# Windowed attention on one core: main scores as 32x128 tiles, small products and small scores in rounds of eight squares

## The chip, the cores and the metric

The kernel runs on one core of a Trainium2 chip. The metric is the device time of one execution in microseconds, median of three runs. A core has a TensorE (matrix products, results in PSUM), a VectorE, a ScalarE and a GpSimd engine (POOL in the rows), each with its own instruction stream; they wait for each other through semaphores. SyncE (SP) issues most DMAs.

## The reference, cut to what matters

Eight images of 256 channels and 96x96 pixels go through one layer. The part that the change touches is the windowed attention: each image is cut into windows of 12x12 pixels, and each window has 8 heads of 32 channels.

```
B, C, H, W = (8, 256, 96, 96)
HEADS, WS = (8, 12)
HD = C // HEADS
SCALE = HD ** (-0.5)
L = WS * WS
...
win = xh.reshape(B, H // WS, WS, W // WS, WS, C).transpose(0, 1, 3, 2, 4, 5).reshape(-1, L, C)
qkv = (win @ qkv_w.T + qkv_b).reshape(-1, L, 3, HEADS, HD).transpose(2, 0, 3, 1, 4)
q, k, v = (qkv[0], qkv[1], qkv[2])
attn = jnp.einsum('bhld,bhmd->bhlm', q, k) * SCALE
bias = rpb_table[REL_IDX].reshape(L, L, HEADS).transpose(2, 0, 1)
attn = jax.nn.softmax(attn + bias[None], axis=-1)
out = jnp.einsum('bhlm,bhmd->bhld', attn, v).transpose(0, 2, 1, 3).reshape(-1, L, C)
out = out @ proj_w.T + proj_b
```

Around it stand a noise mask made from a cosine transform, a 3x3 convolution by channel that is added to the attention's output, a gated cosine transform of the sum, a 1x1 convolution with batch norm, and a GELU.

## The kernel before

The program first makes the noise masks of all images. Then it goes through the images; each has an attention part of 64 steps, written out one after the other, and then the transforms and the 1x1 convolution. At the end the batch norm and the GELU run over a scratch copy of the result.

A step G of the attention handles two neighbouring windows (v = 0, 1) and four heads (j = 0 to 3, one half of the channels, hg = G % 2). Eight steps make a strip, which is one row of eight windows; T = G % 8 is the step's place in its strip, and an image has strips 0 to 7. Two steps in a row share a pair of windows P = G // 2. A window has L = 144 pixels, which is more than the 128 partitions of a tile, so the scores of a head are computed in two parts: the main scores for 128 of the queries, and the small scores (`psF`) for the 16 others, of all four heads and both windows in one tile. The softmax weights are then transposed on TensorE and multiplied with V, again in a main part over 128 keys (`attend`) and a small part over the 16 other keys (`attend_few`), which adds to the same PSUM banks `psO`.

In step G each engine works at another depth of the pipeline, in an order written by hand:

- TensorE, `step(G)`: a piece of Q of a later pair, transposes of step G's weights (line 1288) in two halves, with one unit of the output projection of the strip before between them (`project`, T = 1 to 6, from strip 1 on), side transposes (1293, 1294), a piece of K, the turning of projected rows (`turn`, line 1346, T = 2 to 7, from strip 1 on), a piece of V, the main products with V, the small products with V, then `score(Y)` for Y = G + 3, and `few_transposes(G + 1)`, which makes the small keys' transposes for the next step.
- VectorE: `scores_out` adds the bias and takes the extreme of each of nine score tiles (line 926), copies side transposes (941, 944), adds the projection (`z_sum`, 992), and does five steps of the 3x3 convolution (960, 974, 979); the last strip has more of them per step.
- ScalarE: `o_out(G - 1)` moves the result of the products with V out of PSUM (666), then nine exps (650), in groups of 2, 3 and 4, between which it evicts the transposes (660), the Q piece (634, 637), and after the exps the K piece (640), the turned rows (`zt_out`, 674) and the V piece (627, 629).
- GpSimd scales the weights by the reciprocal row sums (503, 507, 510) and copies the windows of later pairs (489 to 493).

The scores of head j and window v lie in bank j of PSUM, `psS[j][v]`. `psF`, the side transposes and the turned rows share bank 4. Before `score(Y)` TensorE waits in one place, `wait_apart`, for the turned rows of this step to be evicted (`zt_out`), for the projection's bank (`z_done`) and for the K piece that `score(Y)` reads, which is made in the same step (`taken(("k", ...))`). The semaphore `scores` tells VectorE that the scores are there; `av` tells ScalarE that the products with V are complete. VectorE's `scores_out` also waits for `few_ps`, which the last of the `few_transposes` sets.

All products are fp32. One product of the program shows as two loads and two products in the trace, so that the 40 products of `score` are 80 records.

Of the kernel before, what the change touches and what calls it, by code (L numbers as in the profile page):

```python
# [27 lines left out]
L = WS * WS  # L28
# [41 lines left out]
def build(nc, a, out, B):  # L70
# [7 lines left out]
    with ExitStack() as ctx:  # L78
# [144 lines left out]
        def wait_apart(eng, *waits):  # L223


            values = [v if isinstance(v, int) else eng.snap(v) for _, v in waits]
            for value in values:
                eng.compute_val(value)
            eng.wait_ge(S["consts_in"], 16 * NCONST)
            for (which, _), value in zip(waits, values):  # L230
                eng.wait_ge(which, value)
# [8 lines left out]
        def few_row(j):  # L240

            return 32 * (HG - 1 - j)
# [903 lines left out]
        def _(pe):  # L1146
            def mmul(o, l, r, start=True, stop=True):
                return nc.tensor.matmul(o, l, r, start=start, stop=stop)  # L1148
# [79 lines left out]
            def attention(b):  # L1228
# [24 lines left out]
                def taken(m):  # L1253

                    return S["piece_out"], b * NPIECE + number[m]

                def made_out(m):

                    pe.wait_ge(*taken(m))
# [6 lines left out]

                    pe.wait_ge(*read(X, n))

                def score(X):

                    hg = X % 2
                    for v in range(2):
                        for j in range(HG):
                            at = few_row(j)
                            mmul(psF[at:at + 32], q_sb[32 * j:32 * j + 32, hg, 2 * L + 32 * v:2 * L + 32 * v + 32],
                                 k_sb[32 * j:32 * j + 32, hg, L * v:L * v + L], start=v == 0, stop=v == 1)
                    for v in range(2):
                        for j in range(HG):
                            for c in range(HG - 1, -1, -1):
                                last = mmul(psS[j][v][32 * c:32 * c + 32],  # L1280
                                            q_sb[32 * j:32 * j + 32, hg, L * v + 32 * c:L * v + 32 * c + 32],
                                            k_sb[32 * j:32 * j + 32, hg, L * v:L * v + L])
                    last.then_inc(S["scores"], 1)

                def transposes(G, v):

# [27 lines left out]
                            mmul(psO[v][32 * j:32 * j + 32], v_sb[P % 2][:, ch:ch + 32], pt[:, v, j, :],  # L1314
                                 start=True, stop=False)

                def attend_few(G):

                    P, hg = G // 2, G % 2
                    for v in range(2):  # L1320
                        at = 2 * C + CT * HD * v + HD * hg
                        for j in range(HG):
                            few = slice(32 * j, 32 * j + 32)
                            last = mmul(psO[v][few], v_sb[P % 2][few, at:at + HD], ptf[few, :],
                                        start=False, stop=True)
                    last.then_inc(S["av"], 1)

                def project(m, u, bank, strip_at):

# [20 lines left out]
                def opening(between, freed):  # L1350

                    between[0]()
                    piece(("q", 0, 0), 0)
                    between[1]()
                    piece(("k", 0, 0), 1)
                    between[2]()
                    piece(("q", 1, 0), 5)
                    wait_apart(pe, (S["q_pad"], b + 1), taken(("k", 0, 0)))
                    score(0)
                    freed()  # L1360
                    piece(("k", 1, 0), 6)
                    piece(("v", 0, 0), 7)
                    made_out(("q", 1, 0))
                    piece(("q", 0, 1), 5)
                    wait_apart(pe, taken(("k", 1, 0)), read(0, LC))
                    score(1)
                    piece(("k", 0, 1), 6)
                    made_out(("v", 0, 0))
                    piece(("v", 1, 0), 7)
                    wait_apart(pe, taken(("k", 0, 1)), read(1, LC))  # L1370
                    score(2)
                    few_transposes(0)

                def step(G):

                    s, T = G // NT, G % NT
                    m = b * NS + s - 1
                    made = pieces_of(G)
                    X = G + 2 if G + 2 < NG64 else None
                    Y = G + 3 if G + 3 < NG64 else None  # L1380
                    projected = project_at(T) if s else None
                    turned = turn_at(T) if s else None

                    for i in made[:1]:
                        for x in pieces_of(G - 1):
                            if x[0] == "v":
                                made_out(x)
                        piece(i, bank_of(i))
                    pe.wait_ge(S["norm_done"], b * (3 * NG64) + 3 * G + 3)
                    if G:  # L1390
                        pe.wait_ge(S["o_out"], b * NG64 + G)
                    transposes(G, 0)
                    if projected is not None:
                        if X is not None:
                            chunks_read(X, 2)
                        elif projected:
                            pe.wait_ge(S["z_done"], m * NU + projected)
                        project(m, projected, psRow, s - 1)
                    pe.wait_ge(S["pt_a"], b * (2 * NG64) + 2 * G + 1)
                    transposes(G, 1)  # L1400
                    if X is not None:
                        chunks_read(X, LC)
                    if G:
                        pe.wait_ge(S["pt_d"], b * (2 * NG64) + 2 * G)
                    side_transposes(G)
                    for i in made[1:2]:
                        piece(i, bank_of(i))
                    if turned is not None:
                        pe.wait_ge(S["pt_d"], b * (2 * NG64) + 2 * G + 2)
                        turn(m, turned, psTurn, s - 1)  # L1410
                    for i in made[2:]:
                        made_out(made[0])
                        piece(i, bank_of(i))
                    attend(G)
                    attend_few(G)
                    free = [(S["zt_out"], m * NU + turned + 2)] if turned is not None else []
                    if Y is not None and projected is not None:
                        free.append((S["z_done"], m * NU + projected + 1))
                    if Y is not None:
                        free.append(taken(("k", Y % 2, Y // 2)))  # L1420
                    if free:
                        wait_apart(pe, *free)
                    if Y is not None:
                        score(Y)
                    if G + 1 < NG64:
                        few_transposes(G + 1)

                def rows():

# [163 lines left out]
```

## Time and profile before

| what | value |
|---|---|
| median of the runs | 7872.96 us (three runs, 7866.91 to 7875.8) |
| profiled execution | 7864.25 us, its span 7862.7 us |
| granted clock of TensorE, mean | 0.965 |
| TensorE products busy | 7125.1 us |
| VectorE busy | 4789.3 us |
| ScalarE busy | 5120.4 us |

The profile is of one execution; busy times of TensorE products are modelled from their starts, so that a busy TensorE can still be waiting for its next load. The waits and the order of starts in the timeline tell more. "PEld" is TensorE's loading of the stationary operand, and `128*32` ahead of a shape gives the rows and columns of the array that a tile uses.

### The profile page before, as it was taken

The page shows a single profiled execution, that of the slowest core. Times are in us where ns is not written, and L with a number is a line of the kernel's source. Part 1 is how long each engine was busy: PE and PEld are TensorE (multiplying, and loading weights), DVE is VectorE, ACT ScalarE, POOL GpSimd, SP SyncE. Part 2 cuts the span into 40 slices and gives each one's busy share as a digit, 9 for nine tenths or more (in the row PEclk, how much of TensorE's full clock was granted, in tenths as well). Part 3 has the DMA queues.
Part 4 walks back from the last instruction along what each step waited for, and adds up shares of the span by engine and source line. Part 5 has one row for each costly group of instructions (what it writes and reads, how often), then busy time and mean ns, then how long its engine had stood idle before and what let it go on. Part 6 is the DMA issues. An engine that isn't in the chain of part 4 may idle for free.

```text
span 7862.7 us, 278400 instructions
## 1 busy us (share of the span) xinstructions
PE 7125.1 (91%) x101938; PEld 5635.5 (72%) x101938; DVE 4789.3 (61%) x16580; ACT 5120.4 (65%) x16972; POOL 2482.0 (32%) x3894
## 2 busy tenths in 40 slices
PE   9999899999999999999999999999999999999910
PEld 8999577777777777777777777777777777777700
DVE  4555577457754776477746775577547764777400
ACT  5555688548764886477746775588648864886444
POOL 1111344324431443144323443244314431443200
PEclk9999999999999999999999999999999999999955
DMA  7554010020103100301021100201031003000299
GB/s 129 98 98 91 19 33 25 30 91 32 33 19 101 33 25 29 97 26 33 31 63 52 33 25 31 95 26 33 19 101 33 29 24 97 27 32 17 75 386 405
DMA packets 406440, 525.98 MB, mean 67 GB/s; under 512 B 252768, under 2 KB 355648, under 8 KB 388800
## 3 DMA queue, kind: packets, MB, share of 16 engines
q1 hardware_dynamic: 388864, 431.63, 18.8%
q0 software_dynamic: 16320, 77.56, 2.5%
q8 instruction: 793, 12.99, 0.7%
q14 instruction: 463, 3.79, 0.2%
HBM read 357.18 MB, written 151.95 MB: 65 GB/s over the span
## 4 chain that ended last, share of the span: by engine, by line
PE 82%; ACT 6%; DMA 4%; DVE 4%; issue 3%; SPq 0%; ACTq 0%; DVEq 0%; POOL 0%; POOLq 0%
PE ps L1148 74%; PE ps L1288 5%; ACT work L650 3%; DMA AH<-y_scratch 3%; DVE work L926 2%; PE ps L1346 2%; DMA out<-AH 2%; ACT work L660 1%; PE ps L1294 1%; PE ps L1293 1%; DVE xs L979 0%; ACT work L640 0%; DVE work L1053 0%; ACT AH L674 0%; DVE work L979 0%
## 5 line engine op out<-in xcount | busy, mean ns | idle before, releaser
L650 ACT ACTIVATE work<-work 128x144 f32<-128x144 f32 x4608 | 1854.6, 410 | 779.4 <-DVE work L926 779.4
L1148 PE MATMUL ps<-work 32*32 32x144 f32 (+2 forms) x57478 | 1453.9, 289 | 57.9 <-issue 23.5
L979 DVE SCALAR_TENSOR_TENSOR work<-xs,lw,work 128x570 f32<-128x570 f32 (+1 forms) x1920 | 1446.7, 807 | 0.0
L926 DVE CUSTOM_DVE_ANT_0 work<-ps,negbias 128x144 f32<-128x144 f32 x4608 | 1092.7, 305 | 498.6 <-PE ps L1148 496.7
L1148 PEld LDWEIGHTS ps<-work 32*32 32x32 f32 (+1 forms) x57478 | 1085.9, 104 | 377.1 <-issue 341.6
L503 POOL TENSOR_TENSOR work<-work 128x128 f32<-128x128 f32 x512 | 209.1, 408 | 3312.7 <-DVE work L934 3312.7
L1148 PE MATMUL ps<-work,wqkv 128*128 128x288 f32 x4096 | 1227.1, 422 | 28.1 <-issue 26.6
L510 POOL TENSOR_TENSOR work<-work 128x1152 f32<-128x1152 f32 x512 | 1086.9, 2123 | 0.0
L650 ACT ACTIVATION_READ_ACCUMULATOR work<-work 128x1 f32 x4608 | 893.1, 194 | 0.0
L1148 PEld LDWEIGHTS ps<-work,wqkv 128*128 128x128 f32 x4096 | 705.9, 192 | 169.2 <-issue 39.0
L1148 PE MATMUL ps<-dct,AH 96*96 96x97 f32 (+1 forms) x7168 | 781.2, 261 | 9.7 <-ACT AH L570 9.2
L1148 PEld LDWEIGHTS ps<-inv,work 96*96 96x96 f32 (+1 forms) x5632 | 630.4, 173 | 207.5 <-issue 161.0
L1288 PEld LDWEIGHTS ps<-eye,work 128*128 128x128 f32 x4096 | 498.5, 141 | 362.7 <-ACT work L660 170.5
L1148 PEld LDWEIGHTS ps<-dct,AH 96*96 96x96 f32 (+1 forms) x7168 | 737.5, 178 | 20.1 <-ACT AH L570 11.8
L1288 PE MATMUL ps<-eye,work 128*128 128x128 f32 x4096 | 630.7, 277 | 131.0 <-ACT work L660 123.8
L543 POOL TENSOR_TENSOR work<-work 96x384 f32<-96x384 f32 x512 | 421.1, 822 | 920.7 <-DVE work L1047 920.7
L660 ACT ACTIVATE work<-ps 128x512 f32<-128x512 f32 x1024 | 613.7, 599 | 115.6 <-PE ps L1288 113.0
L1148 PE MATMUL ps<-wqkv,work 128*32 128x64 f32 (+1 forms) x6144 | 633.5, 279 | 0.0
L1148 PE MATMUL ps<-inv,work 96*96 96x96 f32 (+1 forms) x5632 | 627.8, 256 | 0.0
L1148 PE MATMUL ps<-AH,work 128*128 128x384 f32 (+2 forms) x2188 | 608.3, 514 | 9.2 <-DVE work L883 4.7
L1047 DVE TENSOR_SCALAR work<-ps 96x384 uint32<-96x384 uint32 x512 | 283.7, 554 | 521.2 <-PE ps L1148 521.2
L779 ACT ACTIVATE AH<-ps 128x768 f32<-128x768 f32 x192 | 155.6, 810 | 662.0 <-PE ps L1148 662.0
(145 smaller groups left out, 10903.3 us busy)
## 6 DMA issues: line engine op xcount, KB each, us to landing
work<-in_x SPq DMA_DIRECT2D x128, 576.0 KB, 5.3
xs<-in_x SPq DMA_DIRECT2D x64, 1152.0 KB, 5.7
AH<-in_x SPq DMA_DIRECT2D x192, 384.0 KB, 3.4
y_scratch<-AH SPq DMA_DIRECT2D x192, 384.0 KB, 2.5
AH<-y_scratch SPq DMA_DIRECT2D x64, 1152.0 KB, 23.5
out<-AH POOLq DMA_DIRECT2D x64, 1152.0 KB, 17.4
work<-mask_scratch SPq DMA_DIRECT2D x128, 288.0 KB, 3.5
xs<-in_x SPq DMA_DIRECT2D x112, 96.0 KB, 5.5
```

The source lines that it names most:

```text
L503: g.tensor_tensor(early[i], sp[i][:, 0:2 * HG, 0:FEW], rden[i][:, 0:2 * HG].unsqueeze(2).broadcast_to([128, 2 * HG, FEW]), ALU.mult).then_ ...
L510: g.tensor_tensor(sp[i][:, :, FEW:L], sp[i][:, :, FEW:L], rden[i].unsqueeze(2).broadcast_to([128, LC, 128]), ALU.mult).then_inc(S["norm_do ...
L543: g.tensor_tensor(tg[q % 2][0:96], tg[q % 2][0:96], msb[q // 4 % 2][0:96, 4 * (q % 4):4 * (q % 4) + 4].unsqueeze(2) .broadcast_to([96, 4, ...
L650: o = act.activation(sp[i][:, c, :], sp[i][:, c, :], ACT.Exp, scale=-1.0, bias=mn[i][:, c:c + 1], accum_out=den[i][:, c:c + 1])
L660: act.activation(pt[:, v, :, 0:128], psTM, ACT.Copy).then_inc(S["pt_a"], 1)
L779: act.activation(ys[par], ps[:, 4 + 2 * par:6 + 2 * par, 0:384], ACT.Copy).then_inc(S["y_ready"], 1)
L926: v.tensor_tensor_reduce(out=sp[i][:, c, :], in0=psF if j == HG else psS[j][w], in1=negbias[:, X % 2, j, :], scale=1.0, scalar=BIG, op0=AL ...
L979: v.scalar_tensor_tensor(dst[:, ct, :, w0:w1], xs[side][:, ct, y0 + dy:y0 + dy + HS, w0 + dx - 1:w1 + dx - 1], lw[:, ct, tap:tap + 1], dst ...
L1047: v.tensor_scalar(tg[par][0:96].rearrange("p c l -> p (c l)").bitcast(U32), ps[0:96, 2 + par, 0:384].bitcast(U32), 0x7FFFFFFF, None, ALU.b ...
L1148: return nc.tensor.matmul(o, l, r, start=start, stop=stop)
L1288: last = nc.tensor.transpose(psTM[:, j, :], sp[G % 3][:, 2 * j + v, FEW:L], eye[:])
L1346: last = nc.tensor.transpose(ps[0:96, bank, 128 * i:128 * i + 128], branch(strip_at, half)[:, ct, r - HS * half, :], eye[:])
```

## The change

The main scores are no longer computed in 32x32 squares of the array (four to each head and window, one for every 32 queries) but in one tile of 32 rows and 128 columns to each head and window, and they stand right behind the main products with V. The small products with V (`attend_few`) and the small scores (`few_score`) then follow together in `squares`, first both of window 0, then both of window 1, eight squares in each round. The `few_transposes` of the next step come between the main scores and the squares. The waits go apart: K and `z_done` ahead of the main scores, `zt_out` ahead of the small transposes.

```diff
-                def score(X):
+                def few_score(X, v):
+
+                    hg = X % 2
+                    for j in range(HG):
+                        at = few_row(j)
+                        last = mmul(psF[at:at + 32], q_sb[32 * j:32 * j + 32, hg, 2 * L + 32 * v:2 * L + 32 * v + 32],
+                                    k_sb[32 * j:32 * j + 32, hg, L * v:L * v + L], start=v == 0, stop=v == 1)
+                    return last
+
+                def main_scores(X):
 
                     hg = X % 2
                     for v in range(2):
                         for j in range(HG):
-                            at = few_row(j)
-                            mmul(psF[at:at + 32], q_sb[32 * j:32 * j + 32, hg, 2 * L + 32 * v:2 * L + 32 * v + 32],
-                                 k_sb[32 * j:32 * j + 32, hg, L * v:L * v + L], start=v == 0, stop=v == 1)
+                            mmul(psS[j][v], q_sb[32 * j:32 * j + 32, hg, L * v:L * v + 128],
+                                 k_sb[32 * j:32 * j + 32, hg, L * v:L * v + L])
+
+                def squares(G, X):
+
                     for v in range(2):
-                        for j in range(HG):
-                            for c in range(HG - 1, -1, -1):
-                                last = mmul(psS[j][v][32 * c:32 * c + 32],
-                                            q_sb[32 * j:32 * j + 32, hg, L * v + 32 * c:L * v + 32 * c + 32],
-                                            k_sb[32 * j:32 * j + 32, hg, L * v:L * v + L])
-                    last.then_inc(S["scores"], 1)
+                        if G is not None:
+                            attend_few(G, v)
+                        if X is not None:
+                            last = few_score(X, v)
+                    if X is not None:
+                        last.then_inc(S["scores"], 1)
...
                     attend(G)
-                    attend_few(G)
-                    free = [(S["zt_out"], m * NU + turned + 2)] if turned is not None else []
-                    if Y is not None and projected is not None:
-                        free.append((S["z_done"], m * NU + projected + 1))
                     if Y is not None:
-                        free.append(taken(("k", Y % 2, Y // 2)))
-                    if free:
-                        wait_apart(pe, *free)
-                    if Y is not None:
-                        score(Y)
+                        if projected is not None:
+                            pe.wait_ge(S["z_done"], m * NU + projected + 1)
+                        made_out(("k", Y % 2, Y // 2))
+                        main_scores(Y)
+                    if turned is not None:
+                        wait_apart(pe, (S["zt_out"], m * NU + turned + 2))
                     if G + 1 < NG64:
                         few_transposes(G + 1)
+                    squares(G, Y)
```

`attend_few(G, v)` does one window of what `attend_few(G)` did and sets `av` behind window 1. In the three steps that open an image's attention, `score(X)` becomes `main_scores(X)` and `squares(None, X)`.

TensorE's stream in a step of even G that projects and turns (T = 2, 4 or 6), from the V piece's small products (`wqkv,work 32x64`) to the next step's first piece, before. `ps<-work 32x144` are the small and the main products of 32x32 squares, `fold` the small transposes; shapes are those of the result.

```order
L1148 MATMUL ps<-wqkv,work 32x64 x8
L1148 MATMUL ps<-work 32x144 [waits piece_out,pt_d,pt_a]
L1148 MATMUL ps<-work 32x144 x15
L228 ISA
L1148 MATMUL ps<-work 32x144 [waits z_done,piece_out,zt_out,consts_in]
L1148 MATMUL ps<-work 32x144 x39
L1148 MATMUL ps<-fold,work 32x16 [waits norm_done,consts_in]
L1148 MATMUL ps<-fold,work 32x16 x3
L1259 REGISTER_ALU
L1233 REGISTER_ALU [waits piece_out]
L1148 MATMUL ps<-work,wqkv 128x288 [waits xw_ready]
```

The same place of the same engine's stream in the changed kernel.

```order
L1148 MATMUL ps<-wqkv,work 32x64 x8
L1148 MATMUL ps<-work 32x144 [waits piece_out,pt_d,pt_a]
L1148 MATMUL ps<-work 32x144 x7
L1431 REGISTER_ALU
L1259 REGISTER_ALU [waits z_done]
L1148 MATMUL ps<-work 128x144 [waits piece_out]
L1148 MATMUL ps<-work 128x144 x7
L1148 MATMUL ps<-fold,work 32x16 [waits consts_in,norm_done,zt_out]
L1148 MATMUL ps<-fold,work 32x16 x3
L1148 MATMUL ps<-work 32x144 x16
L1259 REGISTER_ALU
L1233 REGISTER_ALU [waits piece_out]
```

Of 16 products with V ahead of the scores, 8 remain there; the wait for `zt_out` has moved from ahead of all the scores to ahead of the small transposes, which now have the 16 squares behind them.

A step with a projection and nothing to turn (odd G, T = 1) in the changed kernel, from the main products with V on.

```order
L1148 MATMUL ps<-work 32x144 [waits piece_out,pt_d,pt_a]
L1148 MATMUL ps<-work 32x144 x7
L1431 ISA
L1259 REGISTER_ALU [waits z_done]
L1148 MATMUL ps<-work 128x144 [waits piece_out]
L1148 MATMUL ps<-work 128x144 x7
L1148 MATMUL ps<-fold,work 32x16 [waits norm_done,consts_in]
L1148 MATMUL ps<-fold,work 32x16 x3
L1148 MATMUL ps<-work 32x144 x16
```

And in the kernel before.

```order
L1148 MATMUL ps<-work 32x144 [waits piece_out,pt_d,pt_a]
L1148 MATMUL ps<-work 32x144 x15
L228 ISA
L1148 MATMUL ps<-work 32x144 [waits piece_out,z_done,consts_in]
L1148 MATMUL ps<-work 32x144 x39
L1148 MATMUL ps<-fold,work 32x16 [waits norm_done,consts_in]
L1148 MATMUL ps<-fold,work 32x16 x3
```

Here no `zt_out` is waited for in either, and the K piece (`piece_out`) is the wait ahead of the first scores in both. The streams of ScalarE, VectorE and SyncE are the same in both kernels.

## Rows read from the trace of the kernel before

**Rows 1.** The page, part 1: busy us, share of the span and instructions of each engine.

```profile
PE 7125.1 (91%) x101938; PEld 5635.5 (72%) x101938; DVE 4789.3 (61%) x16580; ACT 5120.4 (65%) x16972; POOL 2482.0 (32%) x3894
```

**Rows 2.** Timeline, TensorE, second image, strip 4, T = 5: start, us, records.

```profile
2001.08 0.28 PE L1148 MATMUL ps<-work 32*32 32x144 f32 x1
...
2007.44 0.43 PE L1148 MATMUL ps<-work 128*32 128x144 f32 x8
...
2007.56 0.30 PE L1148 MATMUL ps<-work 128*32 128x144 f32 x4
...
2007.79 0.40 PEld L1148 LDWEIGHTS ps<-work 32*32 32x32 f32 x16 [0.23 <-issue]
2008.40 1.33 PEld L1148 LDWEIGHTS ps<-work 32*32 32x32 f32 x80 [0.21 <-issue]
...
2009.76 0.28 PE L1148 MATMUL ps<-work 32*32 32x144 f32 x1
...
2009.78 0.31 PE L1148 MATMUL ps<-fold,work 32*32 32x16 f32 x8
...
2010.03 0.49 PE L1148 MATMUL ps<-work,wqkv 128*128 128x288 f32 x1
```

**Rows 3.** Timeline, TensorE, the next step (T = 6).

```profile
2016.04 0.43 PEld L1148 LDWEIGHTS ps<-work 128*32 128x32 f32 x16
2016.70 1.72 PEld L1148 LDWEIGHTS ps<-work 32*32 32x32 f32 x96 [0.23 <-issue]
...
2018.43 0.28 PE L1148 MATMUL ps<-work 32*32 32x144 f32 x1
```

**Rows 4.** Timeline, TensorE and ScalarE, end of T = 7 and the T = 0 after it.

```profile
2027.11 0.28 PE L1148 MATMUL ps<-work 32*32 32x144 f32 x1
...
2033.39 0.50 ACT L640 ACTIVATE work<-ps,qb 128x288 f32<-128x288 f32 x1
...
2033.99 1.34 PEld L1148 LDWEIGHTS ps<-work 32*32 32x32 f32 x80 [0.20 <-issue]
...
2035.35 0.28 PE L1148 MATMUL ps<-work 32*32 32x144 f32 x1
```

**Rows 5.** Timeline, ScalarE, end of T = 5 and start of T = 6; in brackets idle time and its end.

```profile
2007.36 0.50 ACT L640 ACTIVATE work<-ps,qb 128x288 f32<-128x288 f32 x1
2007.74 0.60 ACT L674 ACTIVATE AH<-ps 96x512 f32<-96x512 f32 x1
...
2008.56 0.53 ACT L666 ACTIVATE work<-ps,qb 128x288 f32<-128x288 f32 x1
...
2010.66 0.42 ACT L650 ACTIVATE work<-work 128x144 f32<-128x144 f32 x1 [1.58 <-DVE work L926]
...
2011.73 0.60 ACT L660 ACTIVATE work<-ps 128x512 f32<-128x512 f32 x1 [0.16 <-PE ps L1288]
```

**Rows 6.** Groups by shape (busy us, mean ns), and four transposes in the timeline.

```profile
L1148 PEld LDWEIGHTS ps<-work 32*32 32x32 f32 x49152 | 865.7, 104 | 278.7 <-issue 256.6
L1148 PEld LDWEIGHTS ps<-work,wqkv 128*128 128x128 f32 x4096 | 705.9, 192 | 169.2 <-issue 39.0 <-ACT AH L608 0.9
...
L1288 PE MATMUL ps<-eye,work 128*128 128x128 f32 x4096 | 630.7, 277 | 131.0 <-ACT work L660 123.8 <-ACT work L666 5.5 <-POOL work L510 0.7
...
2011.09 0.60 PE L1288 MATMUL ps<-eye,work 128*128 128x128 f32 x4
```

**Rows 7.** Windows, strip 0 of the second image: busy us by engine, clock, DMA.

```profile
1690.00:1750.00 60.00, 54.48 (x1153) 41.23 (x1149) 40.30 (x178) 47.00 (x185) 25.02 (x41) 1.00 0.03 8
```

**Rows 8.** Timeline, VectorE: strip 4 (T = 4 to 5), and the last strip.

```profile
2001.63 0.31 DVE L926 CUSTOM_DVE_ANT_0 work<-ps,negbias 128x144 f32<-128x144 f32 x1 [0.41 <-PE ps L1148]
...
2006.87 0.61 DVE L992 SCALAR_TENSOR_TENSOR work<-ps,pb,work 128x384 f32<-128x384 f32 x1
...
2202.89 0.25 DVE L926 CUSTOM_DVE_ANT_0 work<-ps,negbias 128x144 f32<-128x144 f32 x1
```

**Rows 9.** Waits of TensorE: us in total, times, longest us.

```profile
PE ps L1148 <- issue: 59.7, 48, 4.8
```

More of the change, by code:

```diff
@@ L1315, in attend, with attend_few @@
                                  start=True, stop=False)
-                def attend_few(G):
+                def attend_few(G, v):
                     P, hg = G // 2, G % 2
[L1320 to L1326, printed above, removed]
+                    at = 2 * C + CT * HD * v + HD * hg
+                    for j in range(HG):
+                        few = slice(32 * j, 32 * j + 32)
+                        last = mmul(psO[v][few], v_sb[P % 2][few, at:at + HD], ptf[few, :],
+                                    start=False, stop=True)
+                    if v == 1:
+                        last.then_inc(S["av"], 1)
                 def project(m, u, bank, strip_at):
@@ L1358, in opening @@
                     wait_apart(pe, (S["q_pad"], b + 1), taken(("k", 0, 0)))
-                    score(0)
+                    main_scores(0)
+                    squares(None, 0)
                     freed()
@@ L1365, in opening @@
                     wait_apart(pe, taken(("k", 1, 0)), read(0, LC))
-                    score(1)
+                    main_scores(1)
+                    squares(None, 1)
                     piece(("k", 0, 1), 6)
@@ L1370, in opening @@
                     wait_apart(pe, taken(("k", 0, 1)), read(1, LC))
-                    score(2)
+                    main_scores(2)
+                    squares(None, 2)
                     few_transposes(0)
```

## The prediction

> **What bounds the kernel now.** The page comes first: the TensorE is busy for 91% of the span, ScalarE for 65% [rows 1]. That reads like a TensorE bound, but the share says nothing about who is waited for inside one step G, and the change touches only steps. So I read the timeline of four neighbouring steps of the second image (strip 4, T = 5, 6, 7, and strip 5, T = 0, where T is the step's place in its strip of eight). The mark is the end of a step's last score product, start plus duration of its row: 2001.36, 2010.04, 2018.71 and, one step later, 2027.39; then 2035.63 [rows 2, 3, 4]. The steps take 8.68, 8.67, 8.68 and 8.24 us. All times below count from such a mark.
>
> In T = 5 the chain goes like this. VectorE reads the scores and ScalarE's first exp follows at 0.62; ScalarE then evicts the first transposes at 1.69, after a wait of 0.16 for TensorE [rows 5]. The K piece leaves PSUM (L640) at 2007.86, 6.50 after the mark, and the turned rows (L674) at 2008.34, 6.98 after it [rows 5]. TensorE has finished the main products with V and the small ones and holds until 2008.40, right behind L674; from there to the last score product's end is 1.64 us [rows 2]. In T = 0 nothing is turned: L640 ends at 2033.89, again 6.50 after the mark, the loads go on at 2033.99, and 1.64 us later the scores are out [rows 4]. So two chains through ScalarE set the pace: mark, exps, K eviction, scores (8.24 us), and where rows are turned mark, exps, K, turned rows, scores (8.68 us). T = 6 and T = 7 take the same 8.68; in T = 6 the stretch of 96 small products runs without a hole, so TensorE itself arrives there at the same time [rows 3].
>
> **What the change does to one step.** Each product is two records (fp32), so 64 records of 32x32 main scores become 16 of 32x128; 48 records go.
>
> *Price of the old stretch.* 80 records from the first load at 2008.40 to the last start at 2009.76: 1.36 us, 17 ns each; T = 6 has 96 from 2016.70 to 2018.43, 18 ns each [rows 2, 3]. That is a pace of issue: the four-tile products with V start in sets of four every 0.12 to 0.13 us [rows 2].
>
> *Price of the new stretch, from the first load of the main scores to the last product's end.* Main scores: four tiles j, four records on each. I take them as the products with V go, sets of four every 0.12: 0.37 to the start of the last set. A 128-column load is longer than a 32-column one by 192 - 104 = 88 ns [rows 6], which the first set pays: 0.09. Change of tile shape: from the last set's start at 2007.56 to the next loads at 2007.79 is 0.23 [rows 2]; the step now has one more such change. Small transposes: 0.31 in all with about 0.18 for the last, so 0.13 of starts [rows 2]. The 32 squares at 17 ns: 0.54, and the last runs 0.28. Sum 0.09 + 0.37 + 0.23 + 0.13 + 0.54 + 0.28 = **1.64**, what the old stretch costs from K on. Bounds: the squares lie on eight tiles, at four records each, so 0.37 if only the tiles count (1.47 in all); the top is under the rivals.
>
> *Waits that move.* `zt_out` no longer stands ahead of the scores but behind the main ones. It comes at 6.98; the main scores and the change of shape last until about 6.60 + 0.69 = 7.29, so this wait is covered. What is late next is K: it is ready at 6.50, and by T = 0 the loads follow 0.10 later, at 6.60. `z_done` is waited for earlier, but it comes from L992, which in T = 5 ends at 2007.48 [rows 8], before TensorE gets there at 2007.79.
>
> *What else moves.* The small transposes now stand ahead of the squares. Before, the next step's first piece started 0.27 after the last square's start; now it should start 0.23 after it, as at the other change of shape [rows 2]: 0.04 earlier against the mark, and the ScalarE eviction that waits 0.16 for TensorE [rows 5] passes this on. VectorE need no longer wait for the small transposes; that gain stops at the same 0.16. The products with V are finished only in the squares, so `av` comes late: `o_out` (L666, 0.53) now starts near the mark and not before it. I cost it at nothing: ScalarE idles 1.58 before its first exp [rows 5], and `av` comes eight records (0.14) before the mark, so L666 ends at about 0.45, ahead of the exp at 0.62. Without that cover it would cost up to 0.5 a step. The clock stays at full: strip 0, where TensorE already idles more (54.48 of 60 us), has 1.00 [rows 7].
>
> *Sum.* T = 3, 5, 7 of strips 1 to 6: 6.60 + 1.64 - 0.04 = 8.20, against 8.68: 0.48 less. T = 2, 4, 6: TensorE comes to this point only at 2016.70, 6.66 after the mark, so 8.26 against 8.67: 0.41 less. T = 0 and 1: 8.20 against 8.24: 0.04. A strip gains 2 x 0.04 + 3 x 0.41 + 3 x 0.48 = 2.75, six strips 16.5. Strip 0 turns nothing; taken as T = 0, it gains 8 x 0.04 = 0.3. In the last strip VectorE has more steps to do: at 2202.89 it starts the scores with no idle time before them [rows 8], so I allow 0.3 for its first steps and nothing after. T = 4 of strip 4 leaves VectorE only 0.41 idle [rows 8], which the shorter step just uses up. Per image 17.1, eight images 137 us. TensorE also stands still 48 times for 59.7 us with nothing released ("issue") [rows 9]; with fewer records to bring I take 10 us off, bounds 0 and 60. The profiled execution has 7864.25 us: 7864 - 147 = 7717, and the median of the runs lies 9 above it: **7725 us**. The squares' bound (0.17 less in nearly every step, 56 x 8 of them) reaches to 7650; with the issue bound, to 7600.
>
> **Rivals.**
> *TensorE sets the pace throughout.* Then 48 x 17 ns less 0.11 for the added change of shape (0.23 less the 0.12 that a set streams) = 0.71 a step, 512 steps: 363 + 10, about 7500. The 91% speaks for it; T = 0 and its K speak against.
> *The weight loads of the four row groups go one after another (slower).* No row shows 32x128 tiles. The nearest with 128-column loads are the transposes, four in 0.60 with 0.28 for the last: 0.11 each [rows 6]. 16 x 0.11 = 1.73 for 0.46: 1.27 more in a step. T = 0 then takes 9.47 (+1.23), odd steps +0.79, even +0.85: 7.4 a strip, 44 for six, 10 for strip 0, 3 for the last: 8 x 57 = +460 less 10, about 8320. Against it: in the squares loads of different row groups overlap, 80 loads of 104 ns in 1.33 us [rows 2, 6].
> *Half of it (slower).* Either a row group's second load waits for its first product (sets every 0.11 + 0.12 = 0.23, some 0.42 more), or the squares run four at a time (8 sets x 0.12 = 0.98 for 0.54, 0.44 more). Then odd and even steps end where they did, and T = 0, T = 1 and strip 0 lose 0.40: 8 x 9.5 = +76, less 10: 7940. The gain is used up, with stalls, at about 18.3 / 60 = **0.3 us** more per step between K and the scores' end; this is the point that decides the sign. Against it: the products with V overlap loads with products, since their sets come every 0.12 us.
> The Trainium skill, "TensorE: Matmul & The Clock Gate", Part 3, has loads overlap products in flight only where the row groups differ, which is the first form of this rival and gives 7940. The trace disagrees for the products with V: all their tiles use all rows, and the sets still come at 0.12.
> The same page measured four row tiles at 3.07 times one; by that, an estimate, the main scores take 0.15 longer and the time is some 7790. No run here shows it yet.
>
> **How the numbers follow.** The forecast 0.71 (7640 to 7800), the larger gain 0.07, loads one after another 0.07, half of it 0.12, all of it cancelling 0.03. The three runs differ by 9 us, so 0.2% (16 us) is about what can be told from no change. Faster 0.78, same 0.03, slower 0.19. The range goes from the lower bound, 7610, to 7890, which takes in the cancelling case and the near part of the half case.
>
> **What the new profile would show.** Main scores in four sets at 0.12; steps of T = 2 to 7 at about 8.2 and those of T = 0 hardly changed; the scores' first load right behind L640; L666 just ahead of the first exp, whose idle time falls. The prediction is wrong if the sets come at 0.2 or more, if the squares take over 0.8, or if L640 comes later than 6.5 after the mark.

## The result and the profile after

| | before | after |
|---|---|---|
| median of the runs | 7871.49 us (four runs, 7866.91 to 7875.8) | 7584.01 us (four runs, 7582.85 to 7591.26) |
| profiled execution, span | 7864.25, 7862.7 us | 7591.26, 7589.7 us |
| granted clock of TensorE, mean | 0.965 | 0.964 |

The ratio is 0.9637, with a 95% interval of 0.962 to 0.9654: faster by 3.6%, or 287 us. The forecast was 7725 us, the range 7610 to 7890. The direction is right; the time lies below the range, and the gain is about twice the 147 us that I worked out.

The page of the changed kernel, part 1 (as [rows 1]), then from its part 3 the queue named "instruction" (packets, MB, share of the DMA engines' time).

```profile
PE 6762.8 (89%) x77362; PEld 5174.9 (68%) x77362; DVE 4796.9 (63%) x16580; ACT 5156.2 (68%) x16972; POOL 2518.5 (33%) x3894
...
q8 instruction: 600, 9.83, 0.5%
```

TensorE has 24,576 product records less (48 for each of 512 steps), and is still busy for 89%. The clock and the other engines' instructions are what they were.

TensorE's waits in the changed kernel (us in total, times, longest).

```profile
PE ps L1299 <- ACT work L660: 123.8, 176, 1.7
PE ps L1148 <- ACT work L640: 112.6, 230, 0.7
...
PE ps L1148 <- issue: 41.7, 15, 5.8
```

K's eviction (L640) is now waited for 230 times (32 before). The idle time with nothing released ("issue") goes from 48 times to 15, and from 59.7 us [rows 9] to 41.7. None of the 15 lies between the first and the last score of an image: they stand at the start and the end of an image's attention, and are longer there than before. Between those scores the trace has 34 such times (28.7 us) before.

Timeline of the changed kernel, TensorE and ScalarE, second image, strip 4, T = 3 and the start of T = 4 (the step of which [rows 2] show the like before).

```profile
1929.65 0.29 PE L1148 MATMUL ps<-work 32*32 32x144 f32 x3
...
1935.90 0.49 ACT L640 ACTIVATE work<-ps,qb 128x288 f32<-128x288 f32 x1
...
1936.28 0.59 ACT L674 ACTIVATE AH<-ps 96x512 f32<-96x512 f32 x1
...
1936.44 0.56 PEld L1148 LDWEIGHTS ps<-work 32*128 32x128 f32 x16 [0.34 <-ACT work L640]
...
1936.67 0.42 PE L1148 MATMUL ps<-work 32*128 32x144 f32 x8
...
1936.79 0.42 PE L1148 MATMUL ps<-work 32*128 32x144 f32 x8
...
1937.15 0.22 PE L1148 MATMUL ps<-fold,work 32*32 32x16 f32 x4
...
1937.17 0.33 PE L1148 MATMUL ps<-work 32*32 32x144 f32 x4
...
1937.20 0.20 PE L1148 MATMUL ps<-fold,work 32*32 32x16 f32 x4
...
1937.23 0.67 PE L1148 MATMUL ps<-work 32*32 32x144 f32 x28
...
1937.62 0.28 PE L1148 MATMUL ps<-work 32*32 32x144 f32 x1
...
1937.93 0.53 ACT L666 ACTIVATE work<-ps,qb 128x288 f32<-128x288 f32 x1 [0.79 <-PE ps L1148]
...
1938.63 0.42 ACT L650 ACTIVATE work<-work 128x144 f32<-128x144 f32 x1 [0.17 <-DVE work L926]
```

From mark to mark it takes 7.96 us (1929.94 to 1937.90), where [rows 2] give 8.68 and the forecast said 8.20. K leaves PSUM at 1936.39, 6.45 after the mark, and the first load of the main scores stands 0.05 behind it. The turned rows (L674) end at 1936.87, 0.43 after that load: TensorE no longer waits for them. The main scores run in sets of four, the second 0.23 behind the first, the others 0.12 apart. From 1937.15 the small transposes and the squares start among each other, 0.47 from the first start to the last. `o_out` (L666) begins 0.03 after the mark and ends at 1938.46, ahead of the first exp, whose idle time has gone from 1.58 [rows 5] to 0.17.

The same in T = 0, where nothing is turned ([rows 4] show 8.24 for it).

```profile
1969.89 0.29 PE L1148 MATMUL ps<-work 32*32 32x144 f32 x2
...
1976.13 0.49 ACT L640 ACTIVATE work<-ps,qb 128x288 f32<-128x288 f32 x1
...
1976.68 0.56 PEld L1148 LDWEIGHTS ps<-work 32*128 32x128 f32 x16 [0.77 <-ACT work L640]
...
1977.85 0.29 PE L1148 MATMUL ps<-work 32*32 32x144 f32 x2
```

It is 7.96 too (1970.18 to 1978.14), with K out 6.44 after the mark: one chain through K paces both kinds of step. T = 4 shows another wait. The timeline of TensorE and VectorE at the main scores of T = 2 and of T = 4, and at the latter's end (its mark is 1946.12).

```profile
1927.88 1.38 PE L1148 MATMUL ps<-work 128*32 128x144 f32 x32
...
1928.48 0.56 PEld L1148 LDWEIGHTS ps<-work 32*128 32x128 f32 x16 [0.23 <-ACT work L640]
...
1943.80 0.73 DVE L992 SCALAR_TENSOR_TENSOR work<-ps,pb,work 128x192 f32<-128x192 f32 x2
...
1943.91 1.53 PE L1148 MATMUL ps<-work 128*32 128x144 f32 x32
...
1944.46 2.25 DVE L979 SCALAR_TENSOR_TENSOR work<-xs,lw,work 128x570 f32<-128x570 f32 x3
...
1944.66 0.56 PEld L1148 LDWEIGHTS ps<-work 32*128 32x128 f32 x16 [0.37 <-ACT work L640]
...
1946.75 0.24 DVE L926 CUSTOM_DVE_ANT_0 work<-ps,negbias 128x144 f32<-128x144 f32 x1
```

From the first product with V to the first load of the main scores T = 2 takes 0.60, T = 4 0.75. K had been out for 0.31 by then (at 1944.35, by L640's row of that step); what ends just ahead, at 1944.53, is L992, which sets `z_done`. And VectorE starts the next scores only 0.63 after they are there, where 0.22 is usual in this kernel, with no idle time behind its convolution (L979). T = 4 takes 8.22 and T = 5 8.02.

**Where the 287 us are.** I took the marks of the steps of all eight images, 60 intervals an image. Before they sum to 517.5 us an image, after to 482.4: 35.1 less, 281 in all (outside these intervals 8 are given back; the two profiled executions differ by 273). For each place T in a kind of strip (first, middle, last) I take the median step as the quiet one, and what the sum has beyond these medians as the stalls: 5.4 us an image before, 0.15 after. So 42 us come from stalls that are gone and 239 from quiet steps: 207 in strips 1 to 6, 16 in strip 0, 16 in the last. The forecast had 132, 2 and 2 for these, and 10 for the stalls.

### The profile page after: what moved, and what is told of

It is laid out like the page before. It is cut to its first block, busy times and chain, and to the rows that moved or that the text cites. A ratio compares the mean times of both kernels' runs of the same rounds, so it can differ in the third digit from the quotient of the medians.

```text
span 7589.7 us, 229170 instructions
## 1 busy us (share of the span) xinstructions
PE 6762.8 (89%) x77362; PEld 5174.9 (68%) x77362; DVE 4796.9 (63%) x16580; ACT 5156.2 (68%) x16972; POOL 2518.5 (33%) x3894
## 4 chain that ended last, share of the span: by engine, by line
PE 67%; ACT 14%; DVE 8%; issue 6%; DMA 4%; ACTq 0%; DVEq 0%; SPq 0%; POOL 0%; POOLq 0%
PE ps L1148 62%; ACT work L650 9%; DVE work L926 5%; PE ps L1299 3%; DMA AH<-y_scratch 3%; DMA out<-AH 2%; PE ps L1357 2%; ACT work L640 1%; ACT work L660 1%; DVE work L979 1%; ACT work L637 1%; DVE work L1053 0%; PE ps L1305 0%; PE ps L1304 0%; DVE xs L979 0%
## 5 line engine op out<-in xcount | busy, mean ns | idle before, releaser
L979 DVE SCALAR_TENSOR_TENSOR work<-xs,lw,work 128x570 f32<-128x570 f32 (+1 forms) x1920 | 1465.8, 816 | 0.0
L1148 PE MATMUL ps<-work 32*32 32x144 f32 (+3 forms) x32902 | 1116.1, 292 | 138.3 <-ACT work L640 112.6
L1148 PEld LDWEIGHTS ps<-work 32*32 32x32 f32 (+2 forms) x32902 | 738.7, 125 | 378.3 <-ACT work L640 242.3
```

Source lines behind the costliest of these rows:

```text
L979: v.scalar_tensor_tensor(dst[:, ct, :, w0:w1], xs[side][:, ct, y0 + dy:y0 + dy + HS, w0 + dx - 1:w1 + dx - 1], lw[:, ct, tap:tap + 1], dst ...
```

## The experiments

Each was timed against the kernel before on the same chip; that kernel's medians there lie between 7871 and 7878 us, so that differences of a few us between two rows say nothing. "Stalls" is the figure of the paragraph above, in us per image. It is too low where more than half the steps of one place T stall and the median takes that in: with 8.64 for T = 2, as in the 21 of its 48 steps without a stall, the filler's would be 17.

| run | median us | ratio (95%) | stalls |
|---|---|---|---|
| order of before, main scores as 32x128 tiles | 7785.48 | 0.9882 (0.9866 to 0.9899) | 0.0 |
| order of after, main scores as 32x32 squares | 7848.93 | 0.9968 (0.9958 to 0.9979) | 12.7 |
| after, turned rows waited for ahead of the main scores | 7718.85 | 0.98 (0.9783 to 0.9816) | 0.1 |
| after, products with V and small scores in rounds of their own | 7594.25 | 0.9643 (0.9627 to 0.9659) | 0.2 |
| after, small transposes behind the squares | 7593.52 | 0.9645 (0.9629 to 0.9661) | 0.4 |
| after, K evicted ahead of the last exps | 7479.96 | 0.9497 (0.9481 to 0.9513) | 0.4 |
| before, K evicted ahead of the last exps | 7820.34 | 0.993 (0.9914 to 0.9947) | 7.6 |
| after, 48 filler records a step | 7975.17 | 1.0121 (1.0104 to 1.0138) | 10.1 |

**The tile alone.** The order is that of before; only the loop of the main scores is edited.

```diff
                         for j in range(HG):
-                            for c in range(HG - 1, -1, -1):
-                                last = mmul(psS[j][v][32 * c:32 * c + 32],
-                                            q_sb[32 * j:32 * j + 32, hg, L * v + 32 * c:L * v + 32 * c + 32],
-                                            k_sb[32 * j:32 * j + 32, hg, L * v:L * v + L])
+                            last = mmul(psS[j][v], q_sb[32 * j:32 * j + 32, hg, L * v:L * v + 128],
+                                        k_sb[32 * j:32 * j + 32, hg, L * v:L * v + L])
```

> The order of before, only the main scores as 32x128 tiles (behind the small scores). Tile theory (a stretch lasts as long as its fullest tile, 0.12 us a record; the step's pace is the chain mark, exps, K or turned rows, scores): from K on small scores 0.37 + change of shape 0.21 + main 0.49 + last 0.28 = 1.37 for 1.64, but one more change of shape ahead of the small transposes, so the next piece comes 0.17 later: steps of 8.24 become 8.14, those of 8.68 become 8.58, 45 us in all, with fewer fetch stalls some 40 more: 7790 us. Issue theory (17 ns a record, as in the prediction): nearly the same steps, stalls 10: 7820. If the tile shape alone carried the change: 7590.

Measured 7785.48. Timeline of T = 5: the small scores' loads and the first of the main ones.

```profile
1993.23 0.59 ACT L674 ACTIVATE AH<-ps 96x512 f32<-96x512 f32 x1
...
1993.89 0.43 PEld L1148 LDWEIGHTS ps<-work 32*32 32x32 f32 x16 [0.22 <-issue]
1994.54 0.31 PEld L1148 LDWEIGHTS ps<-work 32*128 32x128 f32 x8 [0.23 <-issue]
```

The first scores still stand behind the turned rows (L674 ends at 1993.82), so 48 records less can shorten only the stretch behind that wait: steps of T = 2 to 7 take 8.61 for 8.68. The stalls are gone, 43 us of the 91 between the medians.

**The order alone.** Main scores again as 64 records of 32x32, at their new place. The waits for K and `z_done` stand in one `wait_apart` again, as in the kernel before; by the rows the first load then follows K by 0.11 and not 0.05.

```diff
                         for j in range(HG):
-                            mmul(psS[j][v], q_sb[32 * j:32 * j + 32, hg, L * v:L * v + 128],
-                                 k_sb[32 * j:32 * j + 32, hg, L * v:L * v + L])
+                            for c in range(HG - 1, -1, -1):
+                                mmul(psS[j][v][32 * c:32 * c + 32],
+                                     q_sb[32 * j:32 * j + 32, hg, L * v + 32 * c:L * v + 32 * c + 32],
+                                     k_sb[32 * j:32 * j + 32, hg, L * v:L * v + L])
...
-                        if projected is not None:
-                            pe.wait_ge(S["z_done"], m * NU + projected + 1)
-                        made_out(("k", Y % 2, Y // 2))
+                        free = [(S["z_done"], m * NU + projected + 1)] if projected is not None else []
+                        wait_apart(pe, *free, taken(("k", Y % 2, Y // 2)))
```

> The order of the changed kernel, main scores as 64 records of 32x32 squares again, behind the main products with V. Tile theory: squares on all 16 tiles are paced by starts, some 12 to 14 ns a record as in the changed kernel's rounds, 0.8 for 0.49, no change of shape behind them: steps of 7.96 become 8.12, stalls of before come back (40 us): 7690 us. Issue theory at 17 ns: 1.09, steps 8.4: 7820 us. In both T = 0 and T = 7 take the same time, since zt_out is covered.

Measured 7848.93. Timeline: first the loads behind a stall in T = 2, then of T = 5 the main scores' loads and the first and last starts of the 40 records behind them (small transposes and squares); then the page's queue of instructions and a row of TensorE's waits.

```profile
1981.92 0.41 PEld L1148 LDWEIGHTS ps<-work 32*32 32x32 f32 x26 [1.88 <-issue]
...
2005.87 0.84 PEld L1148 LDWEIGHTS ps<-work 32*32 32x32 f32 x64 [0.40 <-issue]
...
2006.79 0.23 PE L1148 MATMUL ps<-fold,work 32*32 32x16 f32 x3
...
2007.41 0.29 PE L1148 MATMUL ps<-work 32*32 32x144 f32 x2
...
q8 instruction: 793, 12.99, 0.7%
...
PE ps L1148 <- issue: 105.5, 75, 4.8
```

The order does cover the turned rows: quiet steps take 8.33 in T = 0 and in T = 7 alike. But the stalls more than double, and 7.3 us an image of the 8.7 that the quiet steps gain go into them. Neither half of the change gives much by itself, 91 and 27 us against the kernel before on their chip. Together they give 287. Against this run the tiles do two things: by the marks the quiet steps get shorter, 7.96 for 8.33 in T = 0 (0.06 of it by the form of the wait), 169 us in all, and the stalls go, 100 us.

What TensorE waits for in a stall can be read from the trace. In the four kernels that stall, each of the 189 stalls of over 0.5 us between the marks ends 1.2 to 1.6 us after a packet of 16 KB of the queue "instruction" has landed (at 1980.50 for the stall in the row at 1981.92); of moments picked at random 6% lie so. The queue carries TensorE's instructions: 193 packets fewer go with 49,152 loads and products fewer [rows 1]. So a stall is a wait for instructions; what fills the 1.2 us behind the landing is open.

**Turned rows ahead again.** The wait goes back ahead of all the scores.

```diff
                         made_out(("k", Y % 2, Y // 2))
-                        main_scores(Y)
                     if turned is not None:
                         wait_apart(pe, (S["zt_out"], m * NU + turned + 2))
+                    if Y is not None:
+                        main_scores(Y)
```

> The changed kernel with the wait for the turned rows back ahead of the main scores. If the two chains through ScalarE set the pace: steps of T = 2 to 7 end at 6.93 + 0.06 + 1.46 = 8.44 (for 7.96 to 8.22), those of T = 0 and 1 stay at 7.96; 2.3 us a strip, 118 us in all: 7700 us. If TensorE's own work sets the pace, the wait is worth nothing: 7585 to 7600 us.

Measured 7718.85. Timeline of T = 5 (its marks are 1971.09 and 1979.62), and a row of TensorE's waits.

```profile
1977.43 0.59 ACT L674 ACTIVATE AH<-ps 96x512 f32<-96x512 f32 x1
...
1978.13 0.59 PEld L1148 LDWEIGHTS ps<-work 32*128 32x128 f32 x16 [0.88 <-ACT work L640]
...
PE ps L1148 <- ACT AH L674: 182.3, 320, 1.0
```

The loads stand 0.11 behind L674's end, and steps of T = 2 to 7 take 8.53; T = 0 and 1, which turn nothing, stay at 7.96. (The row at 1978.13 names L640; K had been out for 0.6 by then, and the waits' row has the releaser.) The moved wait is worth about 135 us of the 287 (the two runs were on different chips).

**Rounds apart.** All products with V first, then all small scores, so that neighbouring records use four of the array's squares and not eight.

```diff
                         if G is not None:
                             attend_few(G, v)
+                    for v in range(2):
                         if X is not None:
                             last = few_score(X, v)
```

> The changed kernel with all small products with V first and then all small scores: four tiles at a time and not eight. Tile theory, products starting in program order: eight sets of 0.12 for four, 0.4 to 0.5 more from K to the scores' end, steps 8.35 to 8.45: 7775 to 7800 us. Issue theory (records count, tiles don't): 7585 us. If TensorE takes the small scores ahead of products with V that wait for their tile: 7590 to 7630 us.

Measured 7594.25, and the stretch from the first load to the last start is longer by 0.03 only. Timeline of the squares in T = 3 and of the next step's first piece.

```profile
1937.58 0.44 PEld L1148 LDWEIGHTS ps<-work 32*32 32x32 f32 x28
...
1937.62 0.69 PE L1148 MATMUL ps<-work 32*32 32x144 f32 x28
...
1938.24 0.51 PE L1148 MATMUL ps<-work,wqkv 128*128 128x288 f32 x1
```

28 loads in 0.44, though their order in the program now puts 16 records on the same four squares one after another. In program order, with sets of four 0.12 apart, this would take some 0.4 more. So the eight-square round is not what makes the squares cheap: TensorE starts records for free squares together in either order.

**Small transposes last.** They go behind the squares, as in the kernel before.

```diff
+                    squares(G, Y)
                     if G + 1 < NG64:
                         few_transposes(G + 1)
-                    squares(G, Y)
```

> The changed kernel with the small transposes behind the squares again, as before. The prediction's own account (transposes and squares one after the other, 0.13 of starts): the stretch to the scores' end gets 0.13 shorter and the next piece 0.15 later, no gain, but VectorE again waits for the small transposes: 7590 to 7600 us. If the transposes lie beside the squares on other tiles, as the starts in the changed kernel's trace say: the stretch gets only 0.05 shorter, the next piece 0.1 later: 7600 to 7620 us.

Measured 7593.52, the same as after within the two intervals. By the marks the stretch is 0.04 shorter and the next step's piece comes 0.05 later: the place of these eight records decides nothing.

**K earlier.** ScalarE evicts the K piece after one exp of the last group, not after all four.

```diff
                     if X is not None:
-                        exps(X, 5)
+                        exps(X, 5, 6)
                     for m in made[1:2]:
                         piece_out(m)
+                    if X is not None:
+                        exps(X, 6)
```

> The changed kernel with ScalarE moving the K piece out after the sixth exp and not after the ninth, 1.25 us earlier; the rest as it is. If K sets the pace of most steps: steps of strip 0 and of T = 0 end when TensorE gets there, 7.2 to 7.45 for 7.96, those of T = 7 at the turned rows, 7.8; T = 1 to 6 stay, since VectorE or TensorE has no time left there; 9 to 10 us an image: about 7505 us. If K isn't the bound of those steps: 7584 us.

Measured 7479.96, 104 us below the changed kernel. Timeline of T = 0 (line numbers two higher on TensorE), and TensorE's stalls.

```profile
1945.45 0.29 PE L1150 MATMUL ps<-work 32*32 32x144 f32 x3
...
1950.50 0.50 ACT L640 ACTIVATE work<-ps,qb 128x288 f32<-128x288 f32 x1
...
1951.73 0.56 PEld L1150 LDWEIGHTS ps<-work 32*128 32x128 f32 x16 [0.23 <-issue]
1952.90 0.29 PE L1150 MATMUL ps<-work 32*32 32x144 f32 x2
...
PE ps L1150 <- issue: 48.6, 63, 5.7
```

K is out at 1951.00, 5.26 after the mark; the main scores begin 0.73 later, when TensorE gets there. T = 0 takes 7.45 here and 7.42 in the median, T = 3 and 5 take 7.85, and T = 2 and 6 stay at 8.07. So K was the wait of the changed kernel in T = 0, 3 and 5; in T = 2 and 6 it was TensorE itself. The 63 times with nothing released are no stalls of the kind above: 48 last 0.25 in T = 7, where the small transposes begin 0.10 behind the turned rows (L674), and 15 stand outside the intervals, as in the changed kernel.

**The same edit in the kernel before.**

> The kernel before with the same earlier K piece. Two chains (K, and the turned rows): only steps that turn nothing get shorter, to 8.0 (strip 0: 7.8 to 8.0), 5.3 us an image: about 7830 us; steps of T = 2 to 7 stay at 8.68. If K set the pace of all steps: 7700 us or less. If TensorE's products set it: 7872 us.

Measured 7820.34. Timeline of a step that turns (T = 3, strip 5).

```profile
2045.83 0.50 ACT L640 ACTIVATE work<-ps,qb 128x288 f32<-128x288 f32 x1
...
2047.41 0.59 ACT L674 ACTIVATE AH<-ps 96x512 f32<-96x512 f32 x1
...
2048.07 1.33 PEld L1150 LDWEIGHTS ps<-work 32*32 32x32 f32 x80 [0.21 <-issue]
```

K is out at 2046.33 and nobody takes it for 1.74: the scores begin 0.07 behind L674. Steps of T = 2 to 7 stay at 8.68, those of T = 0 and 1 go to 7.84. The same edit is worth 58 us here and 104 once the turned rows are out of the way.

**Filler.** 24 more products of 16 columns a step (48 records), spread over all 16 squares, into PSUM that nothing reads.

```diff
                         main_scores(Y)
+                        for i in range(24):
+                            j, c = i // 4 % 4, i % 4
+                            mmul(ps[32 * c:32 * c + 32, j, 400:416], eye[32 * j:32 * j + 32, 0:32], eye[32 * j:32 * j + 32, 0:16])
```

> The changed kernel with 24 more small products in each step behind the main scores (16 columns each, on all 16 squares, into columns of PSUM that nothing reads), which brings a step's TensorE records back to the number of before. They lengthen every step that K or TensorE paces by their own 0.6 to 0.7 us: 7580 + 60 x 8 x 0.65 = 7890 us without stalls. If TensorE's stalls with nothing released come from the number of instructions that have to be brought in: single steps are again 0.5 to 2 us longer than their like, 5 to 13 us an image in all: 7930 to 7990 us. If they came from the order or the place of the old scores: steps of one kind all alike, 7890 us.

Measured 7975.17. Timeline of one step (T = 2): the filler's loads, and further on a stall among other loads; then the page's queue of instructions and the waits.

```profile
1999.90 0.49 PEld L1148 LDWEIGHTS ps<-eye 32*32 32x32 f32 x48
...
2002.57 0.14 PEld L1148 LDWEIGHTS ps<-work 32*32 32x32 f32 x3 [1.63 <-issue]
...
q8 instruction: 785, 12.86, 0.7%
...
PE ps L1148 <- issue: 121.3, 97, 5.6
```

With the count of records back where it was, the stalls are back: 97 times with nothing released where the changed kernel has 15, between the marks 75 where it has none, and it is other work's loads that are held up (the row at 2002.57). The filler itself takes 0.49 a step, 10 ns a record.

## Why the prediction was wrong in size, step by step

**The two chains through ScalarE: right.** With K moved ahead, T = 0 fell from 7.96 to 7.42. With the wait for the turned rows put back, T = 2 to 7 rose to 8.53 and T = 0 did not move.

**`zt_out` covered, K late next: right.** K came at 6.45 against my 6.50 less 0.04. The loads followed 0.05 behind it and I had 0.10, taken from rows in which several semaphores were waited for in one place; in the order-alone run, where they are again, it is 0.11.

**Main scores four at a time: right.** From the first set to the last it is 0.49, against 0.09 + 0.37 of mine, so the slower rivals fell: no load waits for its row group, and the row groups do not take turns. The Trainium skill, "TensorE: Matmul & The Clock Gate", Part 3, has loads overlap products only where row groups differ. The trace disagrees here too: each row group has four of these records, their products last 0.28 or more by the profile's model, and sets still follow at 0.12. Its 3.07 for four row tiles stands there for products of 512 columns; the 0.15 more that I estimated from it is not borne out with the 144 of this kernel: 0.03 more.

**The small transposes and "the 32 squares at 17 ns: 0.54": the step that failed.** I added 0.13 for the small transposes and 0.54 for the squares, 0.67 in all, at a pace of issue that I had read in stretches of another make. The 40 records together took 0.47 from first to last start, 12 ns each, transposes and squares side by side. That is 0.20 of the 0.24 by which the steps came out shorter than forecast (7.96 against 8.20); the loads behind K are 0.05, and the rest cancels. From the first load on it is 1.46, where I had 1.64 and named 1.47 as the lower bound, with squares that hold four records each. I took the pace over that bound, although a mean over 80 or 96 records need not hold for a stretch of 40. The runs show how unlike the parts of such a mean are: the 16 small scores, on four squares, load in 0.43 by themselves (tile alone, 27 ns each), 64 main scores on all 16 squares in 0.84 (order alone, 13 ns each). With the bound in place of the pace the forecast was 7650, and with the stalls below, 32 us more, some 7620. By estimate, most of what is left to 7584 is the 0.05 at K in over 400 steps, some 20 us, and the last strip, 14.

**The stalls: 10 us taken, 42 measured.** The bounds were 0 and 60, so the size was open in the prediction. The filler and the order-alone kernel show that the stalls come with the count of records, whatever the order: six kernels with 596 to 601 packets in the queue "instruction" (the changed one among them) stall for 0.4 us an image or less, four with 785 to 793 (before among them) for 5 to 13.

**Strip 0 and the last strip: under-sized.** They gain 16 us each, where I allowed 2. In strip 0 the cause is the same. In the last strip I read one row (2202.89), which stands at the start of T = 4, for nearly all of it. In T = 4 VectorE does set the pace, 9.28 before and 9.27 after; T = 0 to 3 are paced by K and the turned rows there too, and gain 0.28 to 0.69 a step.

**`z_done` ahead of TensorE: wrong in T = 4.** I read it in T = 5 only. In T = 4 the main scores' load comes 0.13 behind L992, 0.15 later than in T = 2; over 48 such steps that is 7 us. This reading is from the rows; no run took the wait away, but with K moved L992 ends earlier in T = 4 (6.39 after the mark for 6.63) and that step takes 8.07, as T = 2 and 6 do. **VectorE "just uses up" the shorter step: nearly.** Around T = 4 it has no idle time left, and it starts the scores 0.2 late behind T = 3 and 0.4 late behind T = 4; K then leaves 0.06 later in T = 5, which takes 8.02.

**`o_out` at nothing: right.** It ends 0.56 after the mark, 0.17 before the exp. **TensorE throughout, some 7500: wrong** for this kernel, since K is waited for 230 times. With K moved the time comes near it (7480); no run shows that this is more than chance.

What is not settled: what sets the pace of small records. It was 17 ns in the old stretch of 80, 13 in the 64 main squares of the order-alone kernel, 12 in the 40 of the changed one and 10 in the filler. Neither the number of records nor the squares settle it: behind 64 main squares (order alone) the same 40 records, in the same order and on the same squares, take 0.62 in the step shown and 0.55 to 0.58 in most quiet steps, where behind 16 records they take 0.47. How many records stand ahead, how many lie on each square and how long they are was not taken apart. Nor is it settled why the instructions come late at some packets and not at others.

## What to carry to other kernels

A pace read in one stretch of small products does not price another: here the same kind of record took 10 to 27 ns, by what stood on its square, beside it and ahead of it. Give such a term both bounds and let the range hold them. Look for the chain that returns to TensorE through another engine: a wait moved behind work that doesn't need it was worth some 135 us here, and moving one eviction ahead of three exps another 104. Of two edits in a long unrolled program, that which removes instructions can be what lets the other pay; here the kernels with a quarter of TensorE's products less lost their stalls as well.

## What the runs showed of the hardware

Small products on free squares start ahead of records that stand before them in the program: in the changed kernel the squares' first four starts (1937.17) lie between two sets of small transposes (1937.15 and 1937.20), though all eight transposes come first. Splitting the rounds cost 0.03 a step.

TensorE can stall for 0.5 to 2.2 us with no semaphore to wait for, while its instructions are brought in. Between the marks it did so for over 0.5 us 33 times before, 69 times with filler and never in the changed kernel, and each time it went on 1.2 to 1.6 us after a 16 KB packet of instructions had landed. Shorter steps go with more of it at the same count of records: with K moved ahead in the kernel before, stalls went from 5.4 to 7.6 us an image.
